# Gather and pooling product on fp16 halves of the normalised tokens, with the order of VectorE and ScalarE work around it changed

## The chip, the cores and the metric

The kernel runs on one core of a Trainium2 chip. The metric is the device time of one execution in microseconds (us). Before the change the median of 3 runs is 2016.33 us (2016.22 to 2018.1).

## The reference, cut to what matters

The input is 128 graphs of 64 nodes with 384 features. A masked graph attention is followed by a block in which each graph routes its tokens: the 10 tokens of a graph with the lowest routing score go through attention, all others through a mixing product with a pooled vector.

```python
normed = _ln(hidden_states, g1, b1)
scores = sigmoid(einsum('bld,d->bl', normed, Wr) + br)
_, idx = top_k(-scores, k)                     # k = 10 of 64 tokens
attn_out = softmax(q @ kk.T / sqrt(dh)) @ v @ Wo + bo
w = scores / (sum(scores) + 1e-06)
pooled = einsum('bl,bld->bd', w, normed)
mix_out = (normed + scores[..., None] * pooled) @ Wm + bm
merged = where(attn_mask, attn_out, mix_out)
h = hidden_states + merged
return h + gelu(_ln(h) @ W1 + bf1) @ W2 + bf2
```

Only the chosen tokens need queries, so the kernel gathers them (10 of each of 8 graphs, 80 columns) before the query product, and forms the 8 pooled vectors in the same product.

## The kernel before, in words

The 8192 tokens are worked in 16 groups of 512 tokens (8 graphs, 4 tiles of 128 tokens). The body of a group is emitted three times: for group 0, for a loop over groups 1 to 14, and for group 15. Each engine has its own instruction list, written out by hand; engines meet through semaphores. TensorE, VectorE, ScalarE and GpSimd are called PE, DVE, ACT and POOL in the rows, the issuing side of SyncE SPq. Every fp32 value that enters a large product is split into an fp16 high half (made by ACT) and an fp16 low half (made by DVE as value minus high half), and a product is three fp16 matmuls.

The second matrix of the feed-forward part of the group before (L1306) is cut into 24 parts of six matmuls that `fill` spreads through the present group, to keep TensorE at work while a chain of small steps runs on the other engines. `FILL[8]`, two parts, stands just ahead of the gather, `FILL[9]`, one part, behind the pooled product.

The stretch around the change, in the order of the work:

- ACT normalises the tokens x1 into `nh` (fp32, L703); TensorE turns them (`turn_nh`) and forms the values (`values2`) and the keys (`keys2`) of the routed attention. One extra column of the values is the routing score's input; ACT takes its exponential (L710).
- DVE makes the score (L1047, L1049) and four diagonal matrices from it (L1052). One fp32 matmul with a matrix of ones (L1485) spreads the scores to all partitions. ACT meanwhile makes `hid` from x1 (L741), and GpSimd adds a bias to x1 once `hid` is made (L569).
- DVE takes `v2_low(3)`, the layer norm statistics of two tiles of the next group's input (`y_stats(g + 1, 0)` and `(g + 1, 1)`, first instruction L883), then eight comparing instructions (L1063, L1065) that count the rank of each token, then the selection matrix Z (L1072), the score columns of a second matrix Y3 (L1077) and of Z (L1078).
- The gather and pooling product (L1493) multiplies `nh` in fp32 with Z, 88 columns: 80 of selection and 8 of scores. An fp32 product runs as two instructions, so its 12 products stand as 24 in the trace. Behind it TensorE turns Z (L1497) and Y3 (L1501) in fp32.
- DVE meanwhile makes the low halves of the keys (`k2_low`, L1006) and `y_stats` of tiles 2 and 3. ACT copies the high halves of the gathered tokens (`gat_hi`, L752) and of the pooled vectors (L754), DVE the low halves (L1093, L1096).
- TensorE forms the queries (`q2`, 27 matmuls of 80 columns, at L1239 as `psum<-gat_hi,w_q_hi` and the like), and the pooled product (`psum<-w_m_hi,pool_hi`). DVE closes the sum of scores (L1099, L1101), a low half of the turned scores (L1102), and adds the query bias (L1110). ACT and DVE lay out the queries' halves in `qB` (L764, L1114).
- TensorE forms the scores of the routed attention (L1522, 72 matmuls); softmax, context, output and mixing follow.

Of the kernel before, what the change touches and what calls it, by code (L numbers as in the profile page):

```python
# [6 lines left out]
F16 = mybir.dt.float16  # L7
# [22 lines left out]
ZW = SELN + GB  # L30
# [16 lines left out]
def gnn_ffn_kernel(nc, x, adj, w, consts, out, groups=GROUPS):  # L47
    ctx = ExitStack()
    with ctx:
# [88 lines left out]
        nh = y  # L138
# [12 lines left out]
        Z = sb("Z", [P, TILES * ZW + 112])  # L151
# [51 lines left out]
        Z_score = along(Z, SELN, 2, ZW + 2)  # L203
# [20 lines left out]
        def ctx_head(buf, i):  # L224
# [10 lines left out]
        BC_BANK, GP_BANK, SELT_BANK, Y3T_BANK, Q2_BANK, PW_BANK, S2_BANK = 2, 4, 5, 0, 1, 3, 2  # L235
# [19 lines left out]
            mix_ps sc_ps mix_read h_ready stats3 norm3 n2_ready t3_ps n2T_hi n2T_lo resid_set  # L255
# [5 lines left out]
        def count(g, per, j):  # L261

            return g * per + j
# [342 lines left out]
        def _(act):  # L606
# [57 lines left out]
            def both(g, feed, more):  # L664
# [40 lines left out]

                def v2_high(t):
# [50 lines left out]
                act.copy(selT[:, :], bank(SELT_BANK, SELN)).then_inc(s["selT_set"], 1)  # L757
                act.wait_ge(s["y3T_ps"], count(g, 1, 1))
                act.activation(sT[:, :], bank(Y3T_BANK, 96), ACT.Copy, accum_out=ssum[:, :]).then_inc(s["sT_hi"], 1)
# [54 lines left out]
        def _(dve):  # L814
            steps = Steps(dve, s["dve_step"])
            dve.memset(ones[:, :], 1.0).then_inc(s["setup_dve"], 1)

# [120 lines left out]
            def both(g, feed, more):  # L938
# [64 lines left out]

                def k2_low(c):
# [36 lines left out]
                low(nT, 3, T2_BANK[3], s["nT_hi"], g, s["nT_lo"])  # L1041
                v2_low(2)
# [10 lines left out]
                last.then_inc(s["diag_set"], 1)  # L1053
                v2_low(3)
# [21 lines left out]
                for v in Y3_score:  # L1076
                    dve.tensor_tensor(v, halves, scores2, ALU.mult)  # L1077
# [582 lines left out]
```

## Time and profile before

| what | value |
|---|---|
| median of 3 runs | 2016.33 us |
| the profiled execution | 2016.0 us |
| its span | 2014.2 us |
| one of the groups 1 to 14 | about 120.7 us |
| TensorE busy | 1927.0 us (96%) |
| VectorE busy | 1147.9 us (57%) |
| ScalarE busy | 939.8 us (47%) |
| GpSimd busy | 732.9 us (36%) |
| mean granted TensorE clock | 0.987 |

1.8 us of the profiled execution lie outside its span. Busy shares are means over the whole execution. The granted clock is a share of 2.4 GHz, so 0.50 is 1.2 GHz. A row of the timeline gives start, duration, engine, line, operation, output and inputs, and in brackets how long the engine had been idle and what released it; a row with a count stands for several instructions, and its duration runs from the start of the first to the end of the last. A DVE instruction may start before the one ahead of it has ended.

### The profile page before, as it was taken

Reading aid. Unit: us, or ns where it says so; the run is one execution under the profiler, and the core shown is the slowest. Engines: PE = TensorE matmul, PEld = TensorE weight load, DVE = VectorE, ACT = ScalarE, POOL = GpSimd, SP = SyncE. Lnnn points to the kernel's source line nnn. Section 1 sums busy time; section 2 is a strip of 40 time slices with the busy share of each in tenths; the row PEclk is TensorE's granted clock in tenths of the full one; section 3 lists DMA queues with packets and bytes.
Section 4 is the critical chain, followed back from the end, with each engine's and each line's share of the span. In section 5 each row is a group of like instructions: output and inputs, shape, how many; then the busy total and the mean of one; then the engine's idle time right before and its main releaser. Section 6 shows DMA issues by size and latency. Waiting matters only on the chain.

```text
span 2014.2 us, 39517 instructions
## 1 busy us (share of the span) xinstructions
PE 1927.0 (96%) x14929; PEld 1197.7 (59%) x14929; DVE 1147.9 (57%) x3073; ACT 939.8 (47%) x1713; POOL 732.9 (36%) x994
## 2 busy tenths in 40 slices
PE   7889999999999999999999999999999999999988
PEld 4655656566565665656566565665656566565654
DVE  7773737547374673737557374673737557374650
ACT  4444453544545444453544545444453544545432
POOL 3332443333334332443334334333443334334312
PEclk9789999999999999999999999999999999999989
DMA  6211011101111101011101111101011110111000
GB/s 178 63 44 23 21 33 35 32 18 35 25 28 32 36 23 25 23 32 35 32 18 35 25 28 32 36 25 25 30 22 35 32 19 33 25 28 32 17 16 16
DMA packets 123085, 65.59 MB, mean 33 GB/s; under 512 B 99802, under 2 KB 122932, under 8 KB 122932
## 3 DMA queue, kind: packets, MB, share of 16 engines
q1 hardware_dynamic: 122932, 63.19, 12.8%
q8 instruction: 140, 2.29, 0.5%
q14 instruction: 13, 0.11, 0.0%
HBM read 25.01 MB, written 12.58 MB: 19 GB/s over the span
## 4 chain that ended last, share of the span: by engine, by line
PE 72%; DVE 16%; ACT 4%; issue 4%; POOL 2%; SPq 1%; DMA 1%; POOLq 0%; ACTq 0%; DVEq 0%
PE psum L1239 34%; PE psum L1306 14%; PE psum L1400 5%; PE psum L1426 4%; PE psum L1522 3%; PE psum L1538 2%; PE psum L1493 2%; PE psum L1410 2%; PE psum L1247 2%; DVE space_g L1052 2%; DVE space_u L1114 1%; DVE ctxT_lo L1177 1%; PE psum L1569 1%; DVE bn L883 1%; DVE space_k L1196 1%
## 5 line engine op out<-in xcount | busy, mean ns | idle before, releaser
L504 POOL TENSOR_TENSOR hT_lo<-space_g,hT_hi 128x512 f16<-128x512 f32 x192 | 221.9, 1156 | 252.4 <-ACT hT_hi L633 252.4
L958 DVE SCALAR_TENSOR_TENSOR space_q_lo<-psum,vecs,space_q_hi 128x512 f16<-128x512 f32 x48 | 36.0, 750 | 404.8 <-ACT space_q_hi L686 404.8
L1306 PE MATMUL psum<-w_hi,hT_hi 128*128 128x384 f16 x768 | 251.7, 328 | 3.0 <-POOL hT_lo L504 2.6
L1306 PE MATMUL psum<-w_lo,hT_hi 128*128 128x384 f16 x768 | 251.0, 327 | 0.0
L1306 PE MATMUL psum<-w_hi,hT_lo 128*128 128x384 f16 x768 | 251.0, 327 | 0.0
L557 POOL TENSOR_TENSOR x<-space_g,xin 128x384 f32<-128x384 f32 x64 | 64.0, 1000 | 453.3 <-DVE space_g L991 453.3
L1239 PE MATMUL psum<-space_q_hi,w_hi 128*128 128x512 f16 x576 | 219.4, 381 | 5.1 <-ACT hT_hi L633 3.6
L1239 PE MATMUL psum<-space_q_lo,w_hi 128*128 128x512 f16 x576 | 219.3, 381 | 0.0
L1239 PE MATMUL psum<-space_q_hi,w_lo 128*128 128x512 f16 x576 | 219.3, 381 | 0.0
L496 POOL TENSOR_TENSOR rstd<-ve,minus_half 128x1 f32<-128x1 f32 (+1 forms) x192 | 115.9, 604 | 220.1 <-DVE neg_mean L892 218.1
L632 ACT ACTIVATE space_g<-psum,vecs 128x512 f32<-128x512 f32 x192 | 132.1, 688 | 122.3 <-PE psum L1239 122.1
L693 ACT ACTIVATE space_p<-space_p 128x768 f32<-128x768 f32 x64 | 54.1, 845 | 202.1 <-DVE space_p L975 202.1
L1239 PE MATMUL psum<-w_v_hi,space_t_hi 128*128 128x384 f16 (+1 forms) x384 | 126.7, 330 | 5.8 <-DVE space_k L1196 5.3
L633 ACT ACTIVATE hT_hi<-psum,vecs 128x512 f16<-128x512 f32 x192 | 130.7, 681 | 0.0
L1239 PE MATMUL psum<-w_v_lo,space_t_hi 128*128 128x384 f16 (+1 forms) x384 | 125.9, 328 | 0.0
L1239 PE MATMUL psum<-w_v_hi,space_t_lo 128*128 128x384 f16 (+1 forms) x384 | 125.9, 328 | 0.0
L1239 PE MATMUL psum<-space_t_hi,w_qk_hi 128*128 128x512 f16 x288 | 109.3, 379 | 0.1
L1239 PE MATMUL psum<-space_t_hi,w_qk_lo 128*128 128x512 f16 x288 | 109.2, 379 | 0.0
L1239 PE MATMUL psum<-space_t_lo,w_qk_hi 128*128 128x512 f16 x288 | 109.2, 379 | 0.0
L1306 PEld LDWEIGHTS psum<-w_hi,hT_hi 128*128 128x128 f16 x768 | 75.1, 98 | 56.7 <-issue 11.5
L1306 PEld LDWEIGHTS psum<-w_hi,hT_lo 128*128 128x128 f16 x768 | 75.3, 98 | 50.2 <-issue 0.7
L1247 PE MATMUL psum<-const,space_n 128*128 128x128 f32 x576 | 85.5, 284 | 19.1 <-ACT space_n L639 8.3
(243 smaller groups left out, 4686.6 us busy)
## 6 DMA issues: line engine op xcount, KB each, us to landing
vB<-space_v SPq DMA_DIRECT2D x256, 49.5 KB, 2.0
xin<-x_dram SPq DMA_DIRECT2D x16, 768.0 KB, 4.7
kB<-space_k SPq DMA_DIRECT2D x256, 48.0 KB, 2.0
out_dram<-resid SPq DMA_DIRECT2D x16, 768.0 KB, 3.4
hT_hi<-L_ffn_W_dram SPq DMA_DIRECT2D x4, 576.0 KB, 4.0
adj_in<-adj_dram SPq DMA_DIRECT2D x16, 128.0 KB, 4.5
hT_lo<-L_ffn_W_dram SPq DMA_DIRECT2D x3, 576.0 KB, 3.9
hT_hi<-L_gnn_Wv_dram SPq DMA_DIRECT2D x1, 576.0 KB, 5.8
```

The lines of the kernel that those rows point to most:

```text
L496: steps.done(pl.tensor_tensor(rstd[:, t, :], ve[:, t, :], minus_half[:, 0:n], ALU.pow))
L504: pl.tensor_tensor(hT[1][:, m, :], gel[m % 2][:, :], hT[0][:, m, :], ALU.subtract)\
L557: pl.tensor_tensor(x1[:, t, :], att[t % 2], xin[:, t, :], ALU.add).then_inc(s["x1_ready"], 1)
L632: act.activation(gel[m % 2], bank(6 + m % 2), ACT.Gelu, bias=bf1[:, m:m + 1])
L633: act.activation(hT[0][:, m, :], bank(6 + m % 2), ACT.Gelu, bias=bf1[:, m:m + 1])\
L693: act.activation(probs[t % 2][:, :, :], probs[t % 2][:, :, :], ACT.Exp).then_inc(s["p_exp"], 1)
L1239: last = pe.matmul(o, lhs(k, a), rhs(k, b), start=(n == 0), stop=(n == total_ - 1))
L1247: last = pe.transpose(bank(o)[:, c * P:(c + 1) * P], src[:, t, c * P:(c + 1) * P], ident)
L1306: last = pe.matmul(bank(6 + t % 2, width=D), hT[a][:, m, t * P:(t + 1) * P], w_2[b][:, m, :], start=(n == 0), stop=(n == 3 * HC - 1))
L1400: last = pe.matmul(o, qT[a][:, c, tok], kB[:, t % 2, k * KC + c, :, own], start=(n == 0), stop=(n == 2))
L1426: last = pe.matmul(o, pT[t % 2][i][:, col], rhs, start=(n == 0), stop=(n == 2))
L1522: last = pe.matmul(bank(S2_BANK, SROWS)[:, b * NODES:(b + 1) * NODES], qB_rows(qB[a], c, b), kT2[k][:, c, b * NODES:(b + 1) * NODES], star ...
```

## The change

`nh` is written in fp32 to the place of `hid` (`space_k`). ACT then makes an fp16 high half of each normalised tile from x1 a second time (`nh_high`), DVE the low half (`nh_low`), both in `space_n`, and only after that ACT overwrites `nh` with `hid`. Z becomes fp16 with 96 columns: selection, high halves of the scores, low halves of the scores. The gather and pooling product is 24 fp16 matmuls of 96 columns. DVE adds the two pooled parts in fp32 (`poolf`), from which ACT and DVE make the pooled halves. The score columns of Y3 and Z move ahead of the comparisons, the turning of Y3 ahead of `FILL[8]`, ACT's copy of it ahead of `gat_hi`. Z is turned in fp16. `y_stats` of tiles 0 and 1 moves behind `k2_low`, that of tiles 2 and 3 behind the query bias.

```diff
-ZW = SELN + GB
+ZW = SELN + 2 * GB
-        nh = y
+        nh = hid
+        nh_halves = [space_n[:, h * TILES * D // 2:(h + 1) * TILES * D // 2].bitcast(F16)
+                     .rearrange("p (t d) -> p t d", d=D) for h in range(2)]
-        Z = sb("Z", [P, TILES * ZW + 112])
+        Z = sb("Z", [P, TILES * ZW + 112], F16)
...
+                def nh_high(t):
+                    act.activation(nh_halves[0][:, t, :], x1[:, t, :], ACT.Identity, bias=norm2[4][:, t, 1:2],
+                                   scale=norm2[3][:, t, 1:2]).then_inc(s["nh_hi"], 1)
...
                 transposed(nT, 3, T2_BANK[3], s["t2_ps"], g, s["nT_hi"])
+                nh_high(0)
                 v2_high(2)
                 also(2)
+                nh_high(1)
                 v2_high(3)
+                nh_high(2)
+                nh_high(3)
                 for t in range(TILES):
+                    act.wait_ge(s["nh_lo"], count(g, TILES, t + 1))
                     act.activation(hid[:, t, :], x1[:, t, :], ACT.Identity, bias=norm2[4][:, t, 0:1],
...
+                act.wait_ge(s["y3T_ps"], count(g, 1, 1))
+                act.activation(sT[:, :], bank(Y3T_BANK, 96), ACT.Copy, accum_out=ssum[:, :]).then_inc(s["sT_hi"], 1)
                 act.wait_ge(s["gp_ps"], count(g, 1, 1))
                 act.copy(gat[0][:, :, :], gp[:, :, 0:SELN]).then_inc(s["gat_hi"], 1)
+                act.wait_ge(s["poolf_set"], count(g, 1, 1))
                 for o in (0, 32, 64):
-                    last = act.copy(pool[0][:, :, o:o + GB], gp[:, :, SELN:ZW])
+                    last = act.copy(pool[0][:, :, o:o + GB], poolf[:, :, :])
...
+                def nh_low(t):
+                    dve.wait_ge(s["nh_hi"], count(g, TILES, t + 1))
+                    dve.tensor_tensor(nh_halves[1][:, t, :], nh[:, t, :], nh_halves[0][:, t, :], ALU.subtract)\
+                       .then_inc(s["nh_lo"], 1)
...
                 low(nT, 3, T2_BANK[3], s["nT_hi"], g, s["nT_lo"])
+                nh_low(0)
                 v2_low(2)
...
                 last.then_inc(s["diag_set"], 1)
+                for v in Y3_score:
+                    last = dve.tensor_tensor(v, halves, scores2, ALU.mult)
+                last.then_inc(s["y3_set"], 1)
+                for e in range(2):
+                    steps.done(dve.tensor_scalar(Z_score[e], score[:, :].unsqueeze(2), half[:, e:e + 1], None, ALU.mult))
                 v2_low(3)
                 also(2)
-                if more:
-                    y_stats(g + 1, 0)
-                    y_stats(g + 1, 1)
+                steps.settle()
+                for e in range(2):
+                    dve.scalar_tensor_tensor(Z_score_lo[e], score[:, :].unsqueeze(2), half[:, e:e + 1], Z_score[e],
+                                             ALU.mult, ALU.subtract)
+                nh_low(1)
+                nh_low(2)
+                nh_low(3)
 
                 dve.wait_ge(s["bc_ps"], count(g, 1, 1))
...
                 if more:
-                    y_stats(g + 1, 2)
-                    y_stats(g + 1, 3)
+                    y_stats(g + 1, 0)
+                    y_stats(g + 1, 1)
                 dve.wait_ge(s["gat_hi"], count(g, 1, 1))
-                dve.wait_ge(s["pool_hi"], count(g, 1, 1))
                 dve.tensor_tensor(gat[1][:, :, :], gp[:, :, 0:SELN], gat[0][:, :, :], ALU.subtract)\
                    .then_inc(s["gat_lo"], 1)
+                steps.done(dve.tensor_copy(poolf[:, :, :], gp[:, :, SELN:SELN + GB]))
+                steps.settle()
+                dve.tensor_tensor(poolf[:, :, :], gp[:, :, SELN + GB:ZW], poolf[:, :, :], ALU.add)\
+                   .then_inc(s["poolf_set"], 1)
+                dve.wait_ge(s["pool_hi"], count(g, 1, 1))
...
                    .then_inc(s["q2_set"], 1)
+                if more:
+                    y_stats(g + 1, 2)
+                    y_stats(g + 1, 3)
                 for i in range(HQ):
                     dve.wait_ge(s["qB_hi"], count(g, HQ, i + 1))
...
                 keys2(2)
                 also(FFN_1)
+                pe.wait_ge(s["y3_set"], count(g, 1, 1))
+                pe.wait_ge(s["v2_lo"], count(g, TILES, TILES))
+                for t in range(TILES):
+                    last = pe.transpose(bank(Y3T_BANK, 96)[:, t * P:(t + 1) * P], Y3_tiles[:, t, :], ident)
+                last.then_inc(s["y3T_ps"], 1)
                 fill(FILL[8])
 
+                pe.wait_ge(s["nh_lo"], count(g, TILES, TILES))
                 pe.wait_ge(s["z_set"], count(g, 1, 1))
                 for c in range(KC):
                     for t in range(TILES):
-                        last = pe.matmul(bank(GP_BANK)[:, c * ZW:(c + 1) * ZW], nh[:, t, c * P:(c + 1) * P],
-                                         Z_tiles[:, t, :], start=(t == 0), stop=(t == TILES - 1))
+                        for h in range(2):
+                            last = pe.matmul(bank(GP_BANK)[:, c * ZW:(c + 1) * ZW], nh_halves[h][:, t, c * P:(c + 1) * P],
+                                             Z_tiles[:, t, :], start=(t == 0 and h == 0),
+                                             stop=(t == TILES - 1 and h == 1))
```

## Rows read from the trace of the kernel before

**Rows 1.** Page, chain that ended last, shares of the span by engine.
```profile
PE 72%; DVE 16%; ACT 4%; issue 4%; POOL 2%; SPq 1%; DMA 1%; POOLq 0%; ACTq 0%; DVEq 0%
```

**Rows 2.** Timeline of VectorE in one of the groups 1 to 14.
```profile
1064.11 2.38 DVE L1052 TENSOR_SCALAR space_g<-const,score 128x128 f32<-128x128 f32 x4
...
1068.75 0.34 DVE L1063 SCALAR_TENSOR_TENSOR scratch<-psum,score,const 128x128 f16<-128x128 f32 x1
...
1071.46 0.31 DVE L1077 TENSOR_TENSOR Y<-const,score 128x8 f32<-128x8 f32 x3
...
1071.77 2.06 DVE L1006 SCALAR_TENSOR_TENSOR space_q_lo<-psum,vecs,space_q_hi 128x512 f16<-128x512 f32 x3
1073.75 0.55 DVE L883 BATCH_NORM_STATS2 bn<-xin 128x6 f32<-128x384 f32 x1
...
1075.62 0.40 DVE L1093 TENSOR_TENSOR gat_lo<-psum,gat_hi 128x240 f16<-128x240 f32 x1
1075.93 0.35 DVE L1096 TENSOR_TENSOR pool_lo<-psum,pool_hi 128x24 f16<-128x24 f32 x3
1076.54 0.15 DVE L1099 TENSOR_SCALAR ssum_e<-ssum 96x1 f32<-96x1 f32 x1 [0.27 <-ACT sT L759]
...
1077.63 0.41 DVE L1110 TENSOR_TENSOR q<-psum,vecs 128x240 f32<-128x240 f32 x1
1078.58 1.65 DVE L1114 TENSOR_TENSOR space_u<-q,space_p 32x240 f16<-32x240 f32 x4 [0.54 <-ACT space_p L764]
```

**Rows 3.** Timeline of TensorE in the same group.
```profile
1066.72 1.02 PE L1485 MATMUL psum<-space_g,ones 128*128 128x512 f32 x2
...
1071.31 0.33 PE L1306 MATMUL psum<-w_hi,hT_lo 128*128 128x384 f16 x1
1071.90 2.91 PE L1493 MATMUL psum<-Z,space_n 128*128 128x88 f32 x24 [0.27 <-DVE Z L1078]
1074.65 0.60 PE L1497 MATMUL psum<-const,Z 128*80 128x128 f32 x4
1075.09 0.60 PE L1501 MATMUL psum<-const,Y 128*96 128x128 f32 x4
1076.07 0.21 PE L1239 MATMUL psum<-gat_hi,w_q_hi 128*128 128x80 f16 x1 [0.38 <-DVE gat_lo L1093]
...
1077.04 0.34 PE L1239 MATMUL psum<-w_m_hi,pool_hi 128*96 128x384 f16 x1
...
1080.28 0.24 PE L1522 MATMUL psum<-space_q_hi,space_p 128*120 128x64 f16 x1 [0.62 <-DVE space_u L1114]
```

**Rows 4.** Timeline of ScalarE in the same group.
```profile
1063.55 2.50 ACT L741 ACTIVATE space_k<-x,nmr,rstd 128x384 f32<-128x384 f32 x4
...
1069.72 0.69 ACT L747 ACTIVATE space_q_hi<-psum,vecs 128x512 f16<-128x512 f32 x1 [2.11 <-PE psum L1239]
1074.85 0.36 ACT L752 CAST gat_hi<-psum 128x240 f16<-128x240 f32 x1 [4.45 <-PE psum L1493]
```

**Rows 5.** Timeline of GpSimd in the same group.
```profile
1064.35 3.97 POOL L569 TENSOR_TENSOR x<-x,bf_bc 128x384 f32<-128x384 f32 x4 [3.02 <-ACT space_k L741]
```

**Rows 6.** Instructions of two lines on VectorE: ns min/median/max, first and last start.
```profile
L1052 DVE TENSOR_SCALAR space_g<-const,score x64: 277/655/1040, 79.4 to 1909.9; 128x128 f32<-128x128 f32 x64
L874 DVE TENSOR_TENSOR w_lo<-hT_hi,w_hi x3: 545/1261/1262, 146.2 to 148.5; 128x384 f16<-128x384 f32 x3
```

**Rows 7.** Group 0 in the chain of waits; group 15 in VectorE's timeline.
```profile
89.58 4.61 PE psum L1493 x24
1919.46 0.41 DVE L1093 TENSOR_TENSOR gat_lo<-psum,gat_hi 128x240 f16<-128x240 f32 x1 [2.15 <-ACT pool_hi L754]
```

**Rows 8.** Busy time by stretch: length, busy (instructions), granted clock, DMA share, GB/s.
```profile
1982.00:1984.00 2.00, 0.00 (x0) 1.00 0.00 0
1986.00:1988.00 2.00, 2.00 (x8) 0.50 0.00 0
146.00:1900.00 1754.00, 1709.71 (x13421) 1056.98 (x13419) 1003.39 (x2687) 832.82 (x1501) 648.22 (x878) 1.00 0.12 28
```

More of the change, by code:

```diff
@@ L202, in gnn_ffn_kernel @@
         Z_sel = along(Z, 0, 2 * TOPK, ZW + 2 * TOPK)
-        Z_score = along(Z, SELN, 2, ZW + 2)
+        Z_score, Z_score_lo = ([along(Z, o + e, 1, ZW + 2) for e in range(2)] for o in (SELN, SELN + GB))
         Y3_tiles = along(Y3, 0, 96, 96)
@@ L752, in both @@
                 act.copy(gat[0][:, :, :], gp[:, :, 0:SELN]).then_inc(s["gat_hi"], 1)
+                act.wait_ge(s["poolf_set"], count(g, 1, 1))
                 for o in (0, 32, 64):
-                    last = act.copy(pool[0][:, :, o:o + GB], gp[:, :, SELN:ZW])
+                    last = act.copy(pool[0][:, :, o:o + GB], poolf[:, :, :])
                 last.then_inc(s["pool_hi"], 1)
                 act.wait_ge(s["selT_ps"], count(g, 1, 1))
-                act.copy(selT[:, :], bank(SELT_BANK, SELN)).then_inc(s["selT_set"], 1)
-                act.wait_ge(s["y3T_ps"], count(g, 1, 1))
-                act.activation(sT[:, :], bank(Y3T_BANK, 96), ACT.Copy, accum_out=ssum[:, :]).then_inc(s["sT_hi"], 1)
+                act.copy(selT[:, :], bank(SELT_BANK, SELN, GROUP // 2).bitcast(F16)).then_inc(s["selT_set"], 1)
                 also(KC)
@@ L1053, in both @@
                 last.then_inc(s["diag_set"], 1)
+                halves = half.unsqueeze(1).to_broadcast([P, TILES, 2])
+                scores2 = score[:, :].unsqueeze(2).to_broadcast([P, TILES, 2])
+                for v in Y3_score:
[3 more added lines that the diff above has]
+                    steps.done(dve.tensor_scalar(Z_score[e], score[:, :].unsqueeze(2), half[:, e:e + 1], None, ALU.mult))
                 v2_low(3)
                 also(2)
-                if more:
-                    y_stats(g + 1, 0)
-                    y_stats(g + 1, 1)
+                steps.settle()
[5 more added lines that the diff above has]
+                nh_low(3)
                 dve.wait_ge(s["bc_ps"], count(g, 1, 1))
@@ L1072, in both @@
                 dve.tensor_tensor(Z_sel, iota.unsqueeze(1).to_broadcast([P, TILES, 2 * TOPK]),
-                                  rank[:, :].unsqueeze(2).to_broadcast([P, TILES, 2 * TOPK]), ALU.is_equal)
-                halves = half.unsqueeze(1).to_broadcast([P, TILES, 2])
-                scores2 = score[:, :].unsqueeze(2).to_broadcast([P, TILES, 2])
-                for v in Y3_score:
-                    dve.tensor_tensor(v, halves, scores2, ALU.mult)
-                dve.tensor_tensor(Z_score, halves, scores2, ALU.mult).then_inc(s["z_set"], 1)
+                                  rank[:, :].unsqueeze(2).to_broadcast([P, TILES, 2 * TOPK]), ALU.is_equal)\
+                   .then_inc(s["z_set"], 1)
                 if first:
@@ L1492, in body @@
                     for t in range(TILES):
-                        last = pe.matmul(bank(GP_BANK)[:, c * ZW:(c + 1) * ZW], nh[:, t, c * P:(c + 1) * P],
-                                         Z_tiles[:, t, :], start=(t == 0), stop=(t == TILES - 1))
+                        for h in range(2):
+                            last = pe.matmul(bank(GP_BANK)[:, c * ZW:(c + 1) * ZW], nh_halves[h][:, t, c * P:(c + 1) * P],
+                                             Z_tiles[:, t, :], start=(t == 0 and h == 0),
+                                             stop=(t == TILES - 1 and h == 1))
                 last.then_inc(s["gp_ps"], 1)
-                for t in range(TILES):
-                    last = pe.transpose(bank(SELT_BANK, SELN)[:, t * P:(t + 1) * P], Z_tiles[:, t, 0:SELN], ident)
-                last.then_inc(s["selT_ps"], 1)
+                if first:
+                    pe.wait_ge(s["ident_set"], 1)
                 pe.wait_ge(s["k2_lo"], count(g, KC, 1))
                 for t in range(TILES):
-                    last = pe.transpose(bank(Y3T_BANK, 96)[:, t * P:(t + 1) * P], Y3_tiles[:, t, :], ident)
-                last.then_inc(s["y3T_ps"], 1)
+                    last = pe.transpose(bank(SELT_BANK, SELN, GROUP // 2).bitcast(F16)[:, t * P:(t + 1) * P],
+                                        Z_tiles[:, t, 0:SELN], ident_h[:, :])
+                last.then_inc(s["selT_ps"], 1)
                 also(FFN_1 + 1)
```

10 lines of the change are left out of this document (7 added, 3 removed).

## The prediction

> **What bounds the kernel now.** I read the chain that ended last first: TensorE makes 72% of it and DVE 16% [rows 1]. TensorE works its list in order and is short of work only where a chain of small steps on other engines is longer than the fill placed beside it, so the question is which waits stand in the stretch that the change touches. The next view is TensorE's timeline of one group [rows 3]. From the spreading of the scores at 1066.72 to the scores of the routed attention at 1080.28 TensorE stands still before the gather (0.27 us), before the query product (0.38) and before L1522 (0.62), each time for DVE. In DVE's timeline of the same stretch [rows 2] the two bracketed waits, 0.27 and 0.54 us, are short: from the comparisons at 1068.75 to the last low half of `qB` DVE is the engine that is behind. After the gather it works off `k2_low` and two `y_stats`, 1071.77 to 1075.62, before it turns to `gat_lo`, though `gat_hi` began at 1074.85 [rows 2, 4]. So a shorter gather product alone moves nothing: TensorE saves time while the next step waits for DVE's queue. I therefore lay DVE's list out anew. Its end is the start of L1522, and everything behind that, into the next group, follows it, with nothing changed there.
>
> **The change part by part**, for one of the groups 1 to 14, in the clock of the rows. In DVE's rows an instruction starts about 0.09 us before the end of the one ahead (`gat_lo` 1075.62 + 0.40 against 1075.93 [rows 2]); I count starts.
>
> *The diagonals.* Four take 2.30 us net now, 655 ns in the median of one, but the fastest takes 277 ns [rows 2, 6]. GpSimd's additions to x1 start at 1064.35, right behind the first diagonal, released by `hid` [rows 5]. After the change ACT first makes `nh_high(2)` and `(3)` at 0.60 us each (four alike take 2.50 [rows 4]), so `hid(0)` ends at about 1065.45 and the additions start after the diagonals. Four at 0.19 end at 1064.87: 1.5 us gained.
>
> *What stands before the comparisons.* Three Y3 columns and two Z columns at 0.08 (four such take 0.31 from 1071.46 to 1071.77 [rows 2]) make 0.39; `v2_low(3)` 0.46; the low score columns 0.16; three `nh_low` at 0.46 (545 ns uncontended [rows 6]) make 1.38. That ends at 1067.26. Two `y_stats`, 1.87 us (1073.75 to 1075.62 [rows 2]), leave this place. But the comparisons also need L1485, which TensorE starts at 1066.72 whatever DVE does, with keys ahead of it, and which ends at 1067.74 [rows 3]. So they start at 1067.78 instead of 1068.75: 0.97 gained. `nh_low(0)` and the first two `nh_high` lie in gaps before the score, where both engines wait for the values; without those gaps they would cost 0.46 and 0.60 each.
>
> *Up to the gather.* Without the four score instructions `k2_low` starts 0.31 earlier still, at 1070.49. ACT is not late for it: `hid(3)` follows the third `nh_low`, and the last key copy waits for TensorE until 1069.72 as now [rows 4]. TensorE's fill ends at 1071.47; the turning of Y3 ahead of it adds 0.44 (1074.65 to 1075.09 for four such [rows 3]), so the gather starts at 1071.91, as now.
>
> *The gather itself.* It takes 24 starts from 1071.90 to about 1074.54 now. The query product makes 27 starts of 80 columns in 0.97 us [rows 3], 36 ns each; at 96 columns 43 ns, so 24 take 1.03, and with 0.2 to drain the result stands at 1073.15. `gat_hi` (0.36 [rows 4]) ends at 1073.5. TensorE saves 1.6 us here, with the fp16 turning of Z some 0.2 more.
>
> *Where it goes.* DVE's `k2_low` and two `y_stats` last as long as before, 3.85 us, so `gat_lo` starts at 1074.34: 1.28 earlier than now, all of it from DVE's own list.
>
> *The pooled sum.* Copy, addition, three ACT copies and the meeting of the engines come before `pool_lo`: 0.19 + 0.20 + 0.39 = 0.78, by small instructions of DVE and three ACT copies at about 0.35. No row shows this round; bounds are 0.35 (the two DVE steps alone) and 1.2 (ACT busy with another copy). I take 0.78, nearest to the 0.54 that DVE waits for a single ACT copy [rows 2]. `pool_lo` then starts at 1075.43, its three take 0.24, and from L1099 to the query bias it is 1.09 as now (1076.54 to 1077.63): 1076.75, 0.88 earlier. The wait of 0.27 before L1099 vanishes, since ACT makes the turned scores ahead of the gather.
>
> *The moved statistics.* Two `y_stats`, 1.87, now stand between the query bias and `qB`'s low halves, in place of a wait of 0.54. L1114 starts at 1076.75 + 0.32 + 1.87 = 1078.94, against 1078.58: 0.36 **later** than now. Behind DVE's queue stands L1522. GpSimd's norms and mask of the next group follow these statistics, and `finish_mask` follows that mask; DVE takes it during the 4.1 us of L1522, so it is covered.
>
> *Contention.* The additions to x1 now run beside `nh_low` and Z. A subtraction of this size with both inputs in SBUF takes 1261 instead of 545 ns beside a GpSimd addition [rows 6]. The gap of 0.5 before L1485's result takes most of one such 0.71; the small steps around Z have no gap. Between 0 and 0.9 per group; I take 0.15, as only the last addition can reach them.
>
> *Ends.* In group 0 the gather takes 4.61 us [rows 7] at the low clock and TensorE is behind, so most of its saving counts: 2.6 of the gather (24 at twice 43 ns remain) and 0.9 of Y3's turning (twice 0.44), less 1.33 for the moved statistics, -2.2. Group 15 has no `y_stats`, and DVE waits 2.15 us for the pooled copy before `gat_lo` [rows 7]: it gains 1.4 there and gives back 0.3 in the pooled sum, -1.1. Setup (a copy of the identity) lies before the first large wait, for the weights.
>
> Sum: 14 x (0.36 + 0.15) = +7.1, less 3.3, +3.8 us on the profiled execution's 2016.0 us (0.33 under the median of 2016.33): **2019.8 us**. About 0.2%, 4.0 us, is what a measurement of this kernel can tell from no change.
>
> *A rule against the rows.* The median diagonal beside GpSimd lost 0.38 us to it (655 against 277 ns [rows 6]). The Trainium skill (SBUF — State Buffer, section "Who interferes with whom") says that a DVE instruction which uses both port pairs and a GpSimd instruction block each other for the whole of an instruction. By that rule, the fourth addition to x1 would hold one of the small steps around Z for up to a whole addition. By rows such an addition is 3.97 / 4 = 0.99 us [rows 5], and 0.99 in place of 0.15 makes 14 x 0.84 = 11.8 us more: 2031.6. The rows show single cases of 1040 ns, but no such median, and the additions should be ending there; I keep it as a rival.
>
> **The rivals.**
> 1. *The clock falls before L1522* (slower). After the change TensorE's fill behind the pooled product ends at about 1078.5 and L1522 starts at about 1080.8: 2.2 us without work, where 0.62 stand now, and 1.5 us stand idle before the query product. Between 146 and 1900 us the granted clock is 1.00 [rows 8]. But after a stretch without matmuls at the end, 1982 to 1984, the clock is 0.50, 1.2 GHz, at 1986 to 1988 [rows 8]. L1522 is thin work, with 64 columns per weight load. It decides if the pause is as good as that stretch. In a group struck, the 2 us that are wholly low in that row cost 1.0, and a low clock through all of L1522 costs up to 4; I take 1.7, nearer to the row: seven groups give 2032, all 14 give 2044.
> 2. *GpSimd's additions collide with Z* (slower): the upper contention bound, 0.9 instead of 0.15, gives 14 x 0.75 = 10.5 more, 2030; from 0.5 us after 1067.26 on every delay counts.
> 3. *DVE's list is shorter than I count* (faster): pooled sum at 0.35, no contention. Then L1522 starts 0.07 earlier than now, and with the ends the sum is -4.3; if group 0 also leaves its low clock sooner, -8: 2008 to 2012. For it speaks that the small instructions are priced one behind the other.
> 4. *Nothing moves*, because the stretch absorbs all: within 0.2%; against it speaks that both queues are in order.
>
> **How the numbers follow.** My forecast, 2016 to 2024 by its bounds, 0.42: 0.28 of it within 0.2%, 0.14 above. Rival 1 0.20 and rival 2 0.14, both slower; rival 3 0.20, faster; rival 4 0.04. So faster 0.20, same 0.32, slower 0.48. As slower holds most but in three sizes, the likeliest single time stays 2019.8. The range reaches from rival 3's low end, 2008, to half of rival 1's span, 2036; beyond lie the groups all struck by the clock, and gains that no row shows.
>
> **What the profile after would show.** Right: diagonals near 0.28 us each, L1063 starting on the heels of L1485, 24 gather matmuls in about 1 us, TensorE then idle for over 1 us until `gat_lo`, two bn instructions between the query bias and L1114, and L1522 led by an idle stretch of about 2 us. Wrong: `gat_lo` waiting for ACT's `gat_hi` (then TensorE was the bound after all), a granted clock below 1.00 in the middle groups (rival 1), `nh_low` or Z's steps near 1 us (rival 2), or L1114 released by ACT rather than by the statistics ahead of it (rival 3).

## The result and the profile after

| what | before | after |
|---|---|---|
| median | 2016.28 us (4 runs) | 2042.66 us (2034.16 to 2066.43, 4 runs) |
| ratio, 95% interval | | 1.0126 [1.0094, 1.0158] |
| profiled execution, its span | 2016.0, 2014.2 us | 2066.43, 2064.6 us |
| mean granted clock of the profiled execution | 0.987 | 0.963 |
| scores spread to first routed score, groups 1 to 14 | 13.6 us | 14.8 us |
| the routed scores themselves, groups 1 to 14 | 4.1 to 4.2 us | 4.1 to 4.2 us in six, 7.0 to 7.4 us in eight |
| from one group to the next | 120.7 us | 121.9 us, or 126.2 us behind one of the eight |

The kernel is slower by 1.3%. The median lies beyond the range of the prediction, 2008 to 2036; two of the four executions, 2034.16 and 2035.89 us, lie just inside its end. The profiled execution of after is the longest of its four; the ratio leaves it out, and the paragraphs on the clock and the sum below say what sets it apart from the one of 2034 us.

**TensorE** in one of the groups 1 to 14 (timeline; the rows of before are [rows 3]):

```profile
1092.08 0.59 PE L1521 MATMUL psum<-space_g,ones 128*128 128x512 f32 x1
...
1097.45 1.18 PE L1536 MATMUL psum<-Z,space_n 128*128 128x96 f16 x24
1098.47 0.39 PE L1544 MATMUL psum<-ident_h,Z 128*80 128x128 f16 x4
1100.83 0.21 PE L1275 MATMUL psum<-gat_hi,w_q_hi 128*128 128x80 f16 x1 [1.98 <-DVE gat_lo L1121]
1102.26 0.36 PE L1275 MATMUL psum<-w_m_hi,pool_hi 128*96 128x384 f16 x1 [0.29 <-DVE rsum L1134]
1106.87 0.24 PE L1566 MATMUL psum<-space_q_hi,space_p 128*120 128x64 f16 x1 [1.97 <-DVE space_u L1150]
```

The gather shrank from 2.91 to 1.18 us, and what it saved stands in the next brackets: 1.98 us without work before the query product (0.38 in [rows 3]) and 1.97 us before the routed scores (0.62). From the spreading of the scores the routed scores begin 14.79 us later; before it was 13.56 (1066.72 to 1080.28).

**VectorE** in the same group (the rows of before are [rows 2]):

```profile
1089.48 0.88 DVE L1074 TENSOR_SCALAR space_g<-const,score 128x128 f32<-128x128 f32 x4
...
1091.23 0.83 DVE L1087 SCALAR_TENSOR_TENSOR Z<-score,const,Z 128x4 f16<-128x4 f32 x2
1091.97 1.48 DVE L1022 TENSOR_TENSOR space_n<-space_k,space_n 128x384 f16<-128x384 f32 x3
1093.38 0.34 DVE L1096 SCALAR_TENSOR_TENSOR scratch<-psum,score,const 128x128 f16<-128x128 f32 x1
...
1095.66 0.60 DVE L1102 TENSOR_TENSOR rank<-cnt_b,cnt_a 128x4 f32<-128x4 f32 x1
1096.30 1.00 DVE L1104 TENSOR_SCALAR unchosen<-rank 128x4 f32<-128x4 f32 x1
1096.38 0.93 DVE L1105 TENSOR_TENSOR Z<-const,rank 128x80 f16<-128x80 f32 x1
1096.53 2.06 DVE L1027 SCALAR_TENSOR_TENSOR space_q_lo<-psum,vecs,space_q_hi 128x512 f16<-128x512 f32 x3
...
1100.38 0.40 DVE L1121 TENSOR_TENSOR gat_lo<-psum,gat_hi 128x240 f16<-128x240 f32 x1
...
1101.58 0.37 DVE L1129 TENSOR_TENSOR pool_lo<-poolf,pool_hi 128x24 f16<-128x24 f32 x3 [0.50 <-ACT pool_hi L770]
...
1102.95 0.41 DVE L1143 TENSOR_TENSOR q<-psum,vecs 128x240 f32<-128x240 f32 x1
1103.28 0.55 DVE L899 BATCH_NORM_STATS2 bn<-xin 128x6 f32<-128x384 f32 x1
...
1105.15 1.67 DVE L1150 TENSOR_TENSOR space_u<-q,space_p 32x240 f16<-32x240 f32 x4
```

`gat_lo` has no bracket: DVE comes to it straight from the statistics, 1.4 us after ACT finished `gat_hi` at 1099.03. Three small rows are long: the two low score columns of Z (L1087, 128x4) take 0.83 us together, `rank`, 128x4, takes 0.60, and `unchosen`, of the same size, 1.00.

**GpSimd** in the same group:

```profile
1090.90 0.99 POOL L573 TENSOR_TENSOR x<-x,bf_bc 128x384 f32<-128x384 f32 x1 [4.20 <-ACT space_k L754]
1093.34 2.90 POOL L573 TENSOR_TENSOR x<-x,bf_bc 128x384 f32<-128x384 f32 x3 [1.45 <-ACT space_k L754]
1096.20 0.20 POOL L513 TENSOR_TENSOR spent<-minus_half 128x1 f32<-128x1 f32 x1
1096.32 0.95 POOL L577 MEMSET space_g<- 120x1024 f32 x1
```

The four additions to x1 ran in one piece before [rows 5]. Now three of them wait for `hid`, which waits for `nh_low`. The first addition, 1090.90 to 1091.89, lies over the low score columns, the first of which ends at 1091.93. The last addition ends at 1096.24 and `rank` at 1096.26; the memset ends at 1097.27 and `unchosen` at 1097.30.

**The clock** (busy time by stretch: length, TensorE's busy time and instructions, granted clock, DMA share, GB/s), behind the pause at 1106.87:

```profile
1106.00:1107.00 1.00, 0.13 (x2) 1.00 0.00 0
1107.00:1108.00 1.00, 1.00 (x14) 0.57 0.00 0
1108.00:1109.00 1.00, 1.00 (x13) 0.50 0.00 0
...
1116.00:1117.00 1.00, 1.00 (x5) 0.50 0.00 0
1117.00:1118.00 1.00, 1.00 (x6) 0.81 0.00 0
```

and three groups later, where the routed scores took 4.1 us:

```profile
1474.00:1475.00 1.00, 0.00 (x1) 1.00 0.00 0
1475.00:1476.00 1.00, 1.00 (x26) 0.89 0.00 0
1476.00:1477.00 1.00, 0.91 (x8) 0.50 0.00 0
...
1479.00:1480.00 1.00, 1.00 (x7) 0.90 0.00 0
1480.00:1481.00 1.00, 0.41 (x3) 1.00 0.00 0
1481.00:1482.00 1.00, 0.96 (x18) 1.00 0.00 0
```

In the first the clock is at 0.50 (1.2 GHz) for some 10 us, from the start of the routed scores on. In the second it falls behind the start of the query product instead, for some 3.4 us, and rises while TensorE would have stood still for DVE anyway: the pause before the routed scores is 0.63 us there in place of 1.97, and nothing is lost. Over 146 to 1900 us the clock is 0.97, against 1.00 in [rows 8]:

```profile
146.00:1900.00 1754.00, 1677.67 (x12978) 0.97 0.12 28
```

**The sum.** From the spreading of group 1 to that of group 15 it is 1741.1 us after and 1689.7 before, 51.4 more, and all else is 1.0 less: that is the 50.4 us between the spans. 14 x 1.2 of DVE's list makes 17, and eight falls at 126.2 - 121.9 = 4.3 make 34. Without the falls that cost time the kernel would stand near 2033; the shortest execution, 2034.16, is about there. The other executions have no trace, but their mean granted clocks fall as their times rise: 0.978, 0.977, 0.970 and 0.963 for 2034.16, 2035.89, 2049.43 and 2066.43 us.

### The profile page after: what moved, and what is told of

Same layout as the page of the kernel before. It is cut to its first block, busy times and chain, and to the rows that moved or that the text cites. A ratio compares the mean times of both kernels' runs of the same rounds, so it can differ in the third digit from the quotient of the medians.

```text
span 2064.6 us, 39771 instructions
## 1 busy us (share of the span) xinstructions
PE 1945.5 (94%) x14929; PEld 1202.6 (58%) x14929; DVE 1179.5 (57%) x3218; ACT 978.2 (47%) x1777; POOL 736.6 (36%) x994
## 4 chain that ended last, share of the span: by engine, by line
PE 72%; DVE 17%; issue 4%; ACT 3%; POOL 2%; SPq 1%; DMA 1%; POOLq 0%; DVEq 0%; ACTq 0%
PE psum L1275 34%; PE psum L1342 14%; PE psum L1566 4%; PE psum L1436 4%; PE psum L1582 4%; PE psum L1462 4%; PE psum L1446 2%; PE psum L1283 2%; DVE bn L899 2%; DVE ctxT_lo L1213 1%; PE psum L1613 1%; DVE space_q_lo L1027 1%; DVE space_u L1150 1%; DVE space_n L1022 1%; DVE space_k L1232 1%
## 5 line engine op out<-in xcount | busy, mean ns | idle before, releaser
L1566 PE MATMUL psum<-space_q_hi,space_p 128*120 128x64 f16 x384 | 87.6, 254 | 23.0 <-DVE space_u L1150 23.0
L1342 PEld LDWEIGHTS psum<-w_hi,hT_hi 128*128 128x128 f16 x768 | 75.9, 99 | 56.8 <-issue 13.6
```

Source lines behind the costliest of these rows:

```text
L1342: last = pe.matmul(bank(6 + t % 2, width=D), hT[a][:, m, t * P:(t + 1) * P], w_2[b][:, m, :], start=(n == 0), stop=(n == 3 * HC - 1))
L1566: last = pe.matmul(bank(S2_BANK, SROWS)[:, b * NODES:(b + 1) * NODES], qB_rows(qB[a], c, b), kT2[k][:, c, b * NODES:(b + 1) * NODES], star ...
```

## The experiments

"The stretch" is the time from the spreading of the scores to the first of the routed scores, in groups 1 to 14. "A pause" is TensorE's idle time ahead of a product. A group is called struck when its routed scores run at the low clock. Behind each time stands the ratio to the kernel before, measured beside it, with its 95% interval.

In the expectations up to that of the pause in the old kernel, the routed scores are counted from a matmul some 0.2 us behind their first (13.8 us before, 15.0 after). What was measured is given from the first: 13.6 and 14.8.

**1. One part of the fill more behind the pooled product**, to take the pause before the routed scores away.

```diff
-FILL = [3, 3, 2, 2, 2, 2, 2, 1, 2, 1, 2, 3, ...
+FILL = [3, 3, 2, 2, 2, 2, 2, 1, 2, 2, 1, 3, ...
```

> The changed kernel with one of the 24 feed-forward parts moved from behind mix(0) (FILL[10] 2 to 1) to ahead of the pause before L1566 (FILL[9] 1 to 2). Theory A (DVE's queue costs 1.2 us in each group; on top of it the clock falls inside L1566 in some groups because TensorE has paused for about 2 us, at 4.2 us each): the spreading of the scores to L1566 stays at 15.0 us, the pause shrinks to about 1 us, L1566 takes 3.9 us in all groups instead of 6.8 in eight of them, and every execution comes out near 2033 us. Rival B (the low clock does not depend on this pause): L1566 still takes 6.8 us in some groups and executions still scatter from 2034 to 2066 us. Rival C (all of the slowdown is the clock): with it gone the time is back at 2016 us.

Measured: 2033.46 us (2031.52 to 2037.69), 1.0088 [1.0069, 1.0107]. The routed scores take 4.1 us in every group from 1 to 15, and the stretch 14.8 to 15.3. TensorE's waits over 800 to 1800 us (total, times, longest):

```profile
PE psum L1605 <- DVE space_g L1188: 10.6, 8, 1.3
...
PE psum L1566 <- DVE space_u L1150: 4.0, 4, 1.0
```

The wait at L1566 fell from 2.0 to 1.0 us at most, and the part taken away is missed behind the routed scores, 1.3 us each time. The costly falls of the clock are gone, and what is left is DVE's list.

**2. GpSimd's additions held until Z stands.**

```diff
-    for t in range(TILES):
-        pl.wait_ge(s["hid_ready"], count(g, TILES, t + 1))
-        pl.tensor_tensor(x1[:, t, :], ...).then_inc(s["x1b_set"], 1)
     pl.wait_ge(s["bc_ps"], count(g, 1, 1))
     rest(1)
     pl.memset(space_g[0:SROWS, :, :], 0.0).then_inc(s["p2z_clear"], 1)
+    pl.wait_ge(s["z_set"], count(g, 1, 1))
+    for t in range(TILES):
+        ...
```

> The changed kernel with GpSimd's four additions to x1 held until Z is set, behind its memset. Theory A, contention part (these additions share SBUF access with DVE's small steps): the low score columns fall from 0.83 us for two to about 0.4, the rank and selection steps from 0.6 and 0.9 us to about 0.2 each, and the spreading of the scores to L1566 falls from 15.0 to about 14.35 us, some 9 us of the whole. Rival (these rows are long for another reason, such as fp16 output of Z): the rows stay long and the stretch stays at 15.0 us.

Measured: 2064.67 us (2061.95 to 2068.41), 1.0252 [1.0231, 1.0274]; the stretch 14.1 us in all groups 1 to 14. VectorE's small instructions (ns min/median/max, first and last start):

```profile
L1087 DVE SCALAR_TENSOR_TENSOR Z<-score,const,Z x32: 224/229/236, 84.1 to 1957.4; 128x4 f16<-128x4 f32 x32
L1102 DVE TENSOR_TENSOR rank<-cnt_b,cnt_a x16: 161/163/164, 88.9 to 1961.5; 128x4 f32<-128x4 f32 x16
L1104 DVE TENSOR_SCALAR unchosen<-rank x16: 169/170/170, 89.1 to 1961.6; 128x4 f32<-128x4 f32 x16
L1105 DVE TENSOR_TENSOR Z<-const,rank x16: 232/233/234, 89.2 to 1961.7; 128x80 f16<-128x80 f32 x16
```

The collision is shown: `rank` 163 ns in place of 606, the selection 233 in place of 926, the stretch 0.7 us shorter. The additions now run beside `k2_low`, which reads PSUM; its three still take 2.06 us, as in the rows above. The time went the other way, because 13 of the 14 groups now run the routed scores at a low clock (5.8 to 6.9 us). The pauses are 1.5 us before the query product and 1.97 before the routed scores.

**3. The statistics back to their old places**: tiles 0 and 1 ahead of the comparisons, 2 and 3 ahead of `gat_lo`.

```diff
                 nh_low(3)
+                if more:
+                    y_stats(g + 1, 0)
+                    y_stats(g + 1, 1)
...
-                    y_stats(g + 1, 0)
-                    y_stats(g + 1, 1)
+                    y_stats(g + 1, 2)
+                    y_stats(g + 1, 3)
...
                    .then_inc(s["q2_set"], 1)
-                if more:
-                    y_stats(g + 1, 2)
-                    y_stats(g + 1, 3)
```

> The changed kernel with the statistics of the next group where they stood before: tiles 0 and 1 ahead of the comparisons, tiles 2 and 3 ahead of gat_lo, none behind the query bias. Theory A (DVE works its list in order and is never out of work here, so the place of 3.7 us of statistics matters little): the spreading of the scores to L1566 stays within 0.3 us of 15.0, and the pause moves from before L1566 (below 1 us) to before the query product (over 3 us), so that the clock falls there instead. Rival D (moving the statistics behind the query bias is what costs): the stretch falls to about 13.8 us as before the change.

Measured: 2045.25 us (2042.3 to 2046.71), 1.0152 [1.0133, 1.0171]; the stretch 15.7 to 16.3 us, the routed scores 4.1 us in every group from 1 to 15. It is 11 us above the shortest execution of the changed kernel and 12 above experiment 1, which also has no costly falls in the routed scores, so the move of all four statistics, taken together, is a gain over their old places and not the fault. The stretch missed what was expected by 0.6 us or more; part of it is the clock, which in all 14 groups now falls in or behind a pause of 2.67 us before the query product, in the group that begins at 1324.22 so:

```profile
1334.00:1335.00 1.00, 0.60 (x17) 1.00 0.00 0
1335.00:1336.00 1.00, 0.54 (x15) 0.79 0.00 0
1336.00:1337.00 1.00, 0.97 (x3) 0.50 0.00 0
```

**4. The statistics of tiles 2 and 3 later still**, behind the pooled vectors' product and behind the third sum, with the finished mask behind the softmax weights.

```diff
                    .then_inc(s["q2_set"], 1)
-                if more:
-                    y_stats(g + 1, 2)
-                    y_stats(g + 1, 3)
...
                    .then_inc(s["pw_set"], 1)
+                if more:
+                    y_stats(g + 1, 2)
...
                 sum_of(2)
                 if more:
-                    finish_mask(g + 1)
+                    y_stats(g + 1, 3)
...
                 last.then_inc(s["p2_set"], 1)
+                if more:
+                    finish_mask(g + 1)
```

> The changed kernel with the statistics of tiles 2 and 3 taken out of the way of the queries: tile 2 into DVE's wait for the R copies, tile 3 behind the third feed-forward sum, the end of the mask behind p2. Theory A: DVE reaches the low halves of qB about 1.3 us earlier (1.87 less, a wait of about 0.5 for ACT returns), the spreading of the scores to L1566 is about 13.7 us, the pause before L1566 below 1 us, no low clock in L1566, and the whole about 2015 us. Rival E (ACT's copies of the queries or the pooled chain set L1566): the stretch stays above 14.5 us and the time above 2027 us.

Measured: 2016.34 us (2013.31 to 2019.52, 10 runs), 1.0002 [0.9988, 1.0015]: level with the kernel before. The stretch is 13.5 us in the groups with a pause before the routed scores and up to 14.3 in those without. In one of the latter (the group that begins at 1308.35) the low clock lies from about 1318.9 to 1322.3, under the pooled product and the fill, and has ended when the routed scores begin at 1322.68. So most of the 26 us lay in two `y_stats` and in the pause that they made.

**5. Experiments 1 and 2 together.**

```diff
-FILL = [3, 3, 2, 2, 2, 2, 2, 1, 2, 1, 2, 3, ...
+FILL = [3, 3, 2, 2, 2, 2, 2, 1, 2, 2, 1, 3, ...
...
+    pl.wait_ge(s["z_set"], count(g, 1, 1))
     for t in range(TILES):
         pl.wait_ge(s["hid_ready"], count(g, TILES, t + 1))
```

> The changed kernel with two edits together: one part of the fill more behind the pooled product (as in the run that moved it), and GpSimd's additions to x1 held back until Z stands (as in the run that held them). If the +1.2 us per group that is left once the clock holds is half contention (low score columns 0.36 for 0.83, rank 0.16 for 0.61, selection 0.23 for 0.93 with GpSimd out of the way) and the clock was all that hid it in the run that held the additions alone: spread to routed scores 14.3 to 14.4 us, routed scores 3.9 in all groups 1 to 14, total 2033.5 - 14 x 0.65 = 2024 (2021 to 2027). If the low clock of the run that held the additions had another source than the pause before the routed scores (the longer pause before the query product, or GpSimd's later work): routed scores of 5.5 us or more stay in most groups and the time stays at 2040 or above.

Measured: 2028.55 us (2025.56 to 2029.97), 1.007 [1.0053, 1.0087]; the stretch 14.1 us in most groups, as expected. The pauses are 1.49 us and 1.0 us, and four of the 14 groups still run the routed scores at a low clock (5.7 to 5.9 us), some 1.5 us each, which is about what the total missed. Against experiment 1 the ratio is 0.0018 lower, some 4 us with the clock included, but the two intervals overlap; the 14 groups of the two traces differ by 3.8 us.

**6. Experiments 2 and 4 together.**

```diff
+    pl.wait_ge(s["z_set"], count(g, 1, 1))
     for t in range(TILES):
         pl.wait_ge(s["hid_ready"], count(g, TILES, t + 1))
...
                    .then_inc(s["pw_set"], 1)
+                if more:
+                    y_stats(g + 1, 2)
...
-                    finish_mask(g + 1)
+                    y_stats(g + 1, 3)
```

> The run with the statistics of tiles 2 and 3 behind the routed work, with GpSimd's additions held until Z stands as well. Contention theory: spread to routed scores 13.8 - 0.65 = 13.1 to 13.2 us, and 2016.3 - 9 = 2007 if the clock holds through the routed scores (they stay at 3.9 us). Rival, that TensorE's own list (keys, turning of Y3, fill) bounds the gather: no more than 0.2 us per group gained, 2013. Clock rival: pauses of 1.5 us or more before the query product bring low clocks in the routed scores, 2030 or more.

Measured: 2007.1 us (2003.08 to 2022.52, 8 runs), 0.9957 [0.9945, 0.997]; the stretch 12.8 to 12.9 us, 0.67 less than in experiment 4. The gather begins straight behind the fill, with no idle time ahead of it, so TensorE's list does set its start; but that is not what sets the stretch (in experiment 7 the gather begins at the same 5.19 us behind the spreading, and the stretch is 0.8 us shorter), and the rival's limit of 0.2 us per group does not hold. The profiled execution, 2022.52 us, is again the longest: in six of its 14 groups the routed scores take 5.2 to 5.3 us, behind pauses of 1.49 and 0.70 us.

**7. All four `y_stats` behind the queries**: one behind the pooled vectors' product, one behind the third sum, one behind the softmax shift, one behind the softmax weights, the finished mask behind the turned weights, and the additions held as in experiment 2.

```diff
                    .then_inc(s["pw_set"], 1)
+                if more:
+                    y_stats(g + 1, 0)
...
                 sum_of(2)
                 if more:
-                    finish_mask(g + 1)
+                    y_stats(g + 1, 1)
...
                                   ALU.subtract).then_inc(s["p2_shift"], 1)
+                if more:
+                    y_stats(g + 1, 2)
...
                 last.then_inc(s["p2_set"], 1)
+                if more:
+                    y_stats(g + 1, 3)
...
                 last.then_inc(s["p2T_lo"], 1)
+                if more:
+                    finish_mask(g + 1)
```

> As the last one, with the statistics of tiles 0 and 1 also taken out from between the key halves and gat_lo: all four tiles now lie behind the pooled vectors' product, the third sum, the softmax shift and the softmax weights, the finished mask behind the turned weights. If DVE's list between comparisons and gat_lo is what holds the queries, gat_lo follows the ACT copy at once: spread to routed scores 12.3 to 12.7 us, routed scores 3.9, 2016.3 - 14 x 1.3 = 1998 (1993 to 2003). Rival: the statistics now delay the softmax (DVE waits there 0.7 us for ACT and 1.3 us for TensorE, two tiles are 1.87 us), and the pause returns behind the routed scores: gain of the stretch kept, but the period no shorter than 120, 2005 to 2012.

Measured: 1993.69 us (1991.39 to 1999.61), 0.9908 [0.989, 0.9926]: faster than both kernels. TensorE, then VectorE, in one group:

```profile
1052.90 0.59 PE L1523 MATMUL psum<-space_g,ones 128*128 128x512 f32 x1
...
1058.09 1.18 PE L1538 MATMUL psum<-Z,space_n 128*128 128x96 f16 x24
1060.17 0.21 PE L1277 MATMUL psum<-gat_hi,w_q_hi 128*128 128x80 f16 x1 [0.67 <-DVE gat_lo L1118]
1061.60 0.36 PE L1277 MATMUL psum<-w_m_hi,pool_hi 128*96 128x384 f16 x1 [0.29 <-DVE rsum L1131]
1064.93 0.24 PE L1568 MATMUL psum<-space_q_hi,space_p 128*120 128x64 f16 x1 [0.70 <-DVE space_u L1144]
```

```profile
1059.70 0.41 DVE L1118 TENSOR_TENSOR gat_lo<-psum,gat_hi 128x240 f16<-128x240 f32 x1 [0.96 <-ACT gat_hi L767]
```

`gat_lo` now has a bracket: DVE waits for ACT, and the shorter gather reaches the queries. The stretch is 12.0 us, a little shorter than expected, and all 14 groups hold the clock through the routed scores (4.1 us).

**8. The pause in the kernel before**: its fill part behind the pooled product moved behind the routed scores.

```diff
-FILL = [3, 3, 2, 2, 2, 2, 2, 1, 2, 1, 2, 3, ...
+FILL = [3, 3, 2, 2, 2, 2, 2, 1, 2, 0, 3, 3, ...
```

> The kernel before, unchanged but for one part of the fill, which goes from behind the pooled product to behind the routed scores: the pause before the routed scores grows from 0.6 to 2.4 us, with the fp32 gather and DVE's list as they were. If the pause makes the clock fall, whatever the gather: routed scores of 5.5 to 7.0 us at a granted clock of 0.50 in most groups, spread to routed scores 13.8 as now, total above 2040. If the low clock came with the fp16 gather (its 24 short matmuls) and not with the pause: routed scores stay at 3.9 us in all groups, total 2016 to 2042 by where the moved part finds room.

Measured: 2057.42 us (2054.87 to 2061.14), 1.0214 [1.0196, 1.0232]. The stretch stays at 13.5 to 13.6 us; in ten of the 14 groups the routed scores take 5.5 to 6.7 us. One group, TensorE and then the clock:

```profile
1469.31 0.24 PE L1522 MATMUL psum<-space_q_hi,space_p 128*120 128x64 f16 x1 [1.59 <-DVE space_u L1114]
```

```profile
1470.00:1471.00 1.00, 1.00 (x22) 1.00 0.00 0
1471.00:1472.00 1.00, 1.00 (x19) 0.84 0.00 0
1472.00:1473.00 1.00, 1.00 (x12) 0.50 0.00 0
...
1478.00:1479.00 1.00, 1.00 (x6) 0.74 0.00 0
```

The old fp32 gather loses the clock as well, once there is a pause of 1.59 us: the low clock did not come with the fp16 gather. The edit also takes six wide matmuls away from ahead of the pause, so by itself it does not tell the pause from the lighter work. Experiment 4 speaks for the pause: with the fill as it was, the pause before the routed scores fell from 1.97 to 0.70 us or nothing, and no group from 1 to 14 was struck.

**9. The order of experiment 7 in the kernel before**, with its fp32 gather: the same edits at the same places.

```diff
                 also(2)
-                if more:
-                    y_stats(g + 1, 0)
-                    y_stats(g + 1, 1)
 
                 dve.wait_ge(s["bc_ps"], count(g, 1, 1))
...
                    .then_inc(s["pw_set"], 1)
+                if more:
+                    y_stats(g + 1, 0)
...
```

> The kernel before, with its fp32 gather, given the same two orders as the fastest run so far: all four y_stats of the next group behind the routed work, GpSimd's additions held until Z stands. Theory: the shorter fp16 gather is worth its time only once DVE's list lets gat_lo follow it. Then the fp32 gather must show as the bound here: the gather starts 0.25 us earlier at most (TensorE's fill ends there), gat_lo waits for ACT's pooled copy, 0.35 earlier than now, spread to routed scores 13.6 - 0.3 = 13.3 us against 12.0 with the fp16 gather, total 2016 - 14 x 0.3 = 2011 (2008 to 2014), some 16 us above the fp16 gather in the same order. Rival: the gain of that run came from the order alone and the gather is worth nothing: 1996 to 2002 here too.

Measured: 2010.22 us (2006.9 to 2018.67, 12 runs), 0.9964 [0.9952, 0.9976]. The stretch is 13.0 us, 0.3 better than expected, since the gather begins 0.43 us earlier and not 0.25, and takes 0.10 less. TensorE in one group:

```profile
1063.13 0.59 PE L1487 MATMUL psum<-space_g,ones 128*128 128x512 f32 x1
...
1067.88 2.81 PE L1495 MATMUL psum<-Z,space_n 128*128 128x88 f32 x24
1071.90 0.21 PE L1241 MATMUL psum<-gat_hi,w_q_hi 128*128 128x80 f16 x1 [0.34 <-DVE gat_lo L1087]
```

The order alone gives 6 us; the fp16 gather with the rest of the change, in the same order and measured beside it in experiment 10, is 15 us faster.

**10. The identity's copy out of the start** of experiment 7.

```diff
-            dve.wait_ge(s["const_in"], 16)
-            dve.tensor_copy(ident_h[:, :], ident).then_inc(s["ident_set"], 1)
...
                 finish_mask(0)
+                dve.wait_ge(s["const_in"], 16)
+                dve.tensor_copy(ident_h[:, :], ident).then_inc(s["ident_set"], 1)
```

> The fastest run so far (1994) with the fp16 copy of the identity moved from the head of DVE's list to behind the first finished mask, so that the first statistics no longer wait for the constants. If that wait stands on the path of the start: first bn instruction 1.2 us earlier, the first spreading of scores 1 to 3 us earlier, total 1991 to 1993 (in the interval of 5 rounds a ratio 0.0005 to 0.0015 lower). If the first group waits for weights anyway: no change, 1994, whatever the first bn does.

Measured: 1995.19 us (1991.28 to 1996.09), 0.9882 [0.9864, 0.99], where experiment 7 has 0.9908 [0.989, 0.9926]: the intervals overlap. The first statistics start at 5.47 us and not at 6.72, but the first spreading of the scores stands at 86.5 us (84.7 in experiment 7). That start lies between 83.9 and 87.4 us in the traces of all these kernels, with and without the wait for the constants, so the 3 us by which after's start lagged before's is no part of the change that could be shown.

## Why the prediction was wrong

**Right.** The diagonals (0.88 us for four), the gather (1.18 us; 1.03 and 0.2 to drain predicted), its whole saving lost before `gat_lo`, the two statistics ahead of `qB`'s low halves (1103.28 to 1105.15, the 1.87 us counted), and an idle stretch of about 2 us ahead of L1566. The main reading, that DVE's queue and not the gather bounds this stretch, is what experiments 4, 6 and 7 bear out. The direction that held most of the chance, slower, was right.

**Wrong: DVE's list, +1.2 us per group and not 0.36 + 0.15.** Subtracting 25.36 brings the group shown onto the clock of the prediction's rows:

| step | before | predicted | measured |
|---|---|---|---|
| first comparison | 1068.75 | 1067.78 | 1068.02 |
| `k2_low` | 1071.77 | 1070.49 | 1071.17 |
| `gat_lo` | 1075.62 | 1074.34 | 1075.02 |
| `pool_lo` | 1075.93 | 1075.43 | 1076.22 |
| query bias | 1077.63 | 1076.75 | 1077.59 |
| `qB`'s low halves | 1078.58 | 1078.94 | 1079.79 |

The list falls behind by 0.24 us before the comparisons and by 0.44 between them and `k2_low`, and 0.11 is the pooled sum (0.89 and not 0.78). The step that failed is the *contention* term, "only the last addition can reach them", 0.15: it measured some 0.7, 0.44 in `rank` under the last addition and 0.24 left of the low score columns under the first, which the prediction had not counted. Its bound of 0.9 held, and its place was named by rival 2. What I missed is a wait that the change itself adds. I had seen that `hid(3)` follows the third `nh_low`, and used it for ACT; but GpSimd's additions wait for `hid` as well, so three of them cannot start at 1065.45 in one piece. They run from 1067.98 to 1070.88, into `rank`, and push the memset onto `unchosen` and Z. The price of such a meeting is the rest of GpSimd's instruction, as the equal ends in GpSimd's and VectorE's rows above show; the memset's part of it does not delay the list, since `k2_low` starts at 1096.53 all the same. (The 1261 ns of [rows 6], from which the prediction read this price, were taken beside a GpSimd subtraction, L516, and not beside an addition.)

The rule of the Trainium skill (SBUF — State Buffer, section "Who interferes with whom") that the prediction weighed and set aside gave 2031.6. The traces agree with its lock: beside an addition `rank`, whose two inputs are in SBUF, takes 606 ns and 163 without one, and what is left once the clock holds (2033.46 in experiment 1) is within 2 us of that time. That nearness is in part luck: the sum had 0.99 us of contention per group where 0.68 was measured, and took off 3.3 us for the ends where 1.0 came.

**Wrong: the price of the clock, and rivals kept apart.** Rival 1 was named with the right pause (2.2 us predicted, 1.97 measured) but given 0.20 and 1.7 us for each group struck. A struck group costs 4.3 us, because the low clock lasts through the routed scores and 3 us behind them, some 10 us in all, and not for the 2 us of the row that I priced it from. The failing step is that choice "nearer to the row": the upper end, "up to 4", was about the truth. And the forecast took rivals 1 and 2 as alternatives, each added to a sum free of the other. They came together, and they are not independent: experiment 2 takes the lateness away and with it 0.5 us of the pause before the query product, and 13 groups are struck where the changed kernel's trace has eight. 14 x 1.2 without the ends is 2033; with none to eight groups struck at 4.3 that is 2033 to 2067, which is where the four runs lie (2034 to 2066). The end of the range, 2036, is not half of rival 1's span either: half way from 2032 to 2044 is 2038, and the median lies beyond both.

**The ends** were predicted at -3.3. Group 0 reaches the next group 0.3 us sooner (group 1's spreading at 221.12 against 221.46), not 2.2. From its own spreading it is 3.4 us shorter, although its routed scores take 6.0 us for 4.2 at the low clock; but that spreading begins 3.0 us later (86.99 against 83.94), which experiment 10 could not tie to the change. Group 15's stretch is 0.8 us shorter against 1.1.

**What stays open** is which pause is harmless. In before, 0.27, 0.38 and 0.62 us in one stretch cost no group its clock in the routed scores, and in experiment 7 neither did 0.67, 0.29 and 0.70; but in experiment 10, with the same pauses as experiment 7, one group of 14 was struck, in experiment 9 two, behind 0.34 and 0.66. In after, one of the six groups at full clock has both long pauses, 1.97 and 1.97 us (the group that begins at 464.94). The executions of one kernel also differ, 2034 to 2066 us here, as they would if the number of struck groups did. No run was made to settle it.

## What to carry to other kernels

When a product gets shorter, ask first which queue the next step stands in: with the fp16 gather the kernel lost 26 us in the first order of the lists; once the work for the next group had left VectorE's list between the comparisons and the queries, and GpSimd's additions waited for Z, the same gather was worth 15 us. For every wait that a change adds, follow all who wait for the waiting instruction's result, off the critical path too, and look at what they will then run beside. Price an idle stretch on TensorE not by its own length alone but by the thin products behind it, which may all run at half clock, and place filler work there first.

## What was not expected of the hardware

Pauses of under 2 us (1.98 and 1.97 in one stretch of the changed kernel, 1.59 in experiment 8) were enough for a low clock of 7 to 10 us, and whether it costs anything depends on where it falls: under the pooled product and the fill, where TensorE waits for VectorE anyway, 3.4 us at 1.2 GHz cost nothing (the window at 1475 to 1480 us). And a kernel can lose by becoming quicker: experiment 2 took 0.7 us from every stretch of the changed kernel and ran at 2064.67 us, where the changed kernel ran at 2042.66.

A GpSimd memset, which reads nothing, held a VectorE `TENSOR_SCALAR` of 128x4 for 1.00 us, to its own end; the same instruction took 0.17 us in experiments 2 and 7, where the memset ran earlier.
